# Four-layer graph network: adds moved to GpSimd, PSUM areas lent otherwise, and five tiles of the first product under way at once

### What is the reference?

```python
def gated(x, adj, theta, W_h, W_t, b_t, degree):      # layers 0 and 2
    norm = ((degree + 1e-06) ** (-0.5))[..., None]     # degree: sum(|adj|) in layer 0, sum(adj) in layer 2
    f_hom = einsum('bnd,de->bne', x, theta) * norm
    f_hom = einsum('bnm,bmd->bnd', adj, f_hom) * norm
    f_het = einsum('bnd,de->bne', x, W_h)
    gate = sigmoid(einsum('bnd,de->bne', x, W_t) + b_t)
    return elu(gate * f_hom + (1.0 - gate) * f_het)

def chain(h, adj, W, conv_w, conv_b):                  # layer 1
    curr = einsum('bni,oi->bno', h, W)
    adj_norm = adj / (adj.sum(axis=2, keepdims=True) + 1e-9)
    out = conv_w[0] * curr
    for k in range(1, 4):
        curr = einsum('bnm,bmo->bno', adj_norm, curr)
        out = out + conv_w[k] * curr
    out = out + conv_b[0]
    return where(out >= 0, out, 0.2 * out)

def last(x, adj, weight, bias):                        # layer 3
    return einsum('bnm,bmo->bno', adj, einsum('bni,io->bno', x, weight)) + bias

# x: (16, 1024, 256) f32, adj: (16, 1024, 1024) f32 of zeros and ones, per layer:
x = layernorm(x + layer(x, adj))
```

### What was edited?

The first product (place 0) advances five tiles together, in the three product banks and both `x_ps` banks; `own_bank` gives the map, and the tiles 5 to 7 follow singly. The turns for place 1 are made behind its tiles 5, 6 and 7 (two there) and not behind 3, 4, 5 and 6. The weight stages borrow other banks (`x_bank`, `logit_in`) and wait for other tiles of the step before. In place 0 the sum `mixed + side` is made by GpSimd (`add_side`). In the last product of the chain ScalarE scales the low half into a buffer (`last_low_sum`), VectorE adds the high half to `side`, and GpSimd adds the buffer (`add_low`). In place 1 the masks of the weight stage stand behind the low part of f, and the third residual of place 0 stands in the weight stage (after tile 6), the fourth at tile 0 of the product. In the diff, `pair_mixed` is the new name of `dve_mix`; pure renamings are left out.

```diff
-BEGUN_TOGETHER = (3, 3, 2, 2, 2, 2, 2, 2)
+BEGUN_TOGETHER = (5, 3, 2, 2, 2, 2, 2, 2)
+TURNS_BEHIND = ({5: (0,), 6: (1,), 7: (2, 3)}, {3: (0,), 4: (1,), 5: (2,), 6: (3,)})
...
+        def own_bank(step, stage, t):
+            if step.place == 0 and t < BEGUN_TOGETHER[0]:
+                return (product_ps[2], product_ps[0], product_ps[1], x_ps[0], x_ps[1])[t]
+            return product_ps[product_number(step, stage, t) % PRODUCT_BANKS]
...
-        def x_banks(step):
-            return x_ps + ([idle_bank(step, 1)] if step.gated else [logit_ps, idle_bank(step, 2)])
+            return own_bank(step, 0, t)
         def x_bank(step, t):
-            return x_banks(step)[t % len(x_banks(step))]
+            if step.gated:
+                return (x_ps[0], x_ps[1], idle_bank(step, 1))[t % 3]
+            return (x_ps[0], x_ps[1], logit_ps, idle_bank(step, 0 if t < 4 else 2))[t % 4]
+        def x_user_before(step, t):
+            return max((e for e in range(t) if x_bank(step, e) is x_bank(step, t)), default=None)
+        def logit_in(step, t):
+            return {1: idle_bank(step, 0), 3: idle_bank(step, 0), 5: idle_bank(step, 0),
+                    6: idle_bank(step, 2)}.get(t, logit_ps)
         def logit_bank(step, t):
-            return (logit_ps, idle_bank(step, 2))[t % 2][:, 0:D]
+            return logit_in(step, t)[:, 0:D]
+        def logit_user_before(step, t):
+            return max((e for e in range(t) if logit_in(step, e) is logit_in(step, t)), default=None)
...
         def residual_places(step):
             if step.layer == 0:
-                return ()
+                return (6,) if step.place else ()
             if step.before().layer == LAST:
...
+                if step.place == 1 and t < 2:
+                    pe.wait_ge(dve_last.sem, dve_last.at(step.before(), PRODUCT_BANKS + t + 1))
+                user = x_user_before(step, t)
+                if user is not None:
+                    pe.wait_ge(dve_f.sem, dve_f.at(step, user + 1))
                 elif t == 0 and step.before():
                     pe.wait_ge(dve_f.sem, dve_f.at(step.before(), T))
-                elif t == banks - 1 and step.before():
-                    pe.wait_ge(dve_last.sem, dve_last.at(step.before(), T - 1 if step.gated else T))
+                elif t >= 2 and step.before():
+                    for b in range(PRODUCT_BANKS):
+                        if x_bank(step, t) is idle_bank(step, b):
+                            pe.wait_ge(dve_last.sem, dve_last.at(step.before(), T - PRODUCT_BANKS + b + 1))
                 tile = slice(t * P, (t + 1) * P)
...
-                    if t >= 2:
-                        pe.wait_ge(dve_logit.sem, dve_logit.at(step, t - 1))
-                    elif t == 1 and step.before():
-                        pe.wait_ge(dve_last.sem, dve_last.at(step.before(), T))
+                    user = logit_user_before(step, t)
+                    if user is not None:
+                        pe.wait_ge(dve_logit.sem, dve_logit.at(step, user + 1))
+                    elif t and step.before():
...
+                if step.place == 0 and t >= PRODUCT_BANKS:
+                    together = BEGUN_TOGETHER[0]
+                    if t < together:
+                        pe.wait_ge(dve_f.sem, dve_f.at(step, T - together + t + 1))
+                    else:
+                        pe.wait_ge(dve_last.sem, dve_last.at(step, t - together + 1))
                     return
-                if stage == 0 and t == 2:
-                    if step.gated:
-                        pe.wait_ge(dve_logit.sem, dve_logit.at(step, T))
-                    return
+                if stage == 0 and t < PRODUCT_BANKS:
+                    bank = idle_bank(step, t)
+                    x_users = [e for e in range(T) if x_bank(step, e) is bank]
+                    logit_users = [e for e in range(T) if step.gated and logit_in(step, e) is bank]
+                    if x_users:
+                        pe.wait_ge(dve_f.sem, dve_f.at(step, x_users[-1] + 1))
+                    if logit_users:
+                        pe.wait_ge(dve_logit.sem, dve_logit.at(step, logit_users[-1] + 1))
+                    if x_users or logit_users:
+                        return
...
-                        if stage == step.last_stage and 3 <= t < 3 + PAIRS and after.layer != LAST:
-                            turn(after, t - 3)
+                        if stage == step.last_stage and after.layer != LAST:
+                            for u in turns_behind(step, t):
+                                turn(after, u)
...
+            def last_low_sum(step, t):
+                n = step.last_stage * T + t
+                act.wait_ge(pe_product.sem, pe_product.at(step, n + 1))
+                buffers = T - LOW_BUFFERS - 2
+                if t >= buffers:
+                    act.wait_ge(pool_last.sem, pool_last.at(step, t - buffers + 1))
+                else:
+                    act.wait_ge(dve_sum.sem, dve_sum.at(step, step.last_stage * T))
+                    if step.place > SLOTS:
+                        act.wait_ge(pool_last.sem, pool_last.at(step.before(), T))
+                nc.scalar.activation(last_low(t), whole_bank(step, step.last_stage, t)[:, D:2 * D], ACT.Copy,
+                                     scale=norms[:, step.slot, CONV + step.last_stage + 1, t:t + 1]
+                                     ).then_inc(act_low.sem, 1)
...
-                source = whole_bank(step, stage, t)
+                source = product_bank(step, stage, t)
                 n = stage * T + t
-                dve.wait_ge(pe_product.sem, pe_product.at(step, n + 1))
+                dve.wait_ge(act_low.sem, act_low.at(step, n + 1))
                 dve.wait_ge(dve_sum.sem, dve_sum.at(step, n - T + 1))
-                tap = norms[:, s, CONV + stage + 1, t:t + 1]
-                nc.vector.scalar_tensor_tensor(side[:, t, :], source[:, D:2 * D], tap,
-                                               side[:, t, :], ALU.mult, ALU.add).then_inc(dve_sum.sem, 1)
-                dve.wait_ge(dve_sum.sem, dve_sum.at(step, n + 1))
-                nc.vector.scalar_tensor_tensor(side[:, t, :], source[:, 0:D], tap,
+                nc.vector.scalar_tensor_tensor(side[:, t, :], source, norms[:, s, CONV + stage + 1, t:t + 1],
                                                side[:, t, :], ALU.mult, ALU.add).then_inc(dve_last.sem, 1)
...
                     dve.wait_ge(pool_gate.sem, pool_gate.at(step, u + 1))
...
-                if t % 2 == 1:
+                if t % 2 == 1 and step.place:
                     dve.wait_ge(dve_last.sem, dve_last.at(step, t + 1))
                     nc.vector.tensor_tensor(mixed[:, u % 2], mixed[:, u % 2], pair(side, u),
-                                            ALU.add).then_inc(dve_mix.sem, 1)
+                                            ALU.add).then_inc(pair_mixed.sem, 1)
 
...
-                    for tile in looked_at(step, False, t):
-                        mask(*tile)
+                    if step.place == 0:
+                        for tile in looked_at(step, False, t):
+                            mask(*tile)
                     if step.gated:
                         logits(step, t)
                     else:
                         dve.wait_ge(pe_x.sem, pe_x.at(step, t + 1))
                     remainder(step, 0, t, x_bank(step, t)[:, 0:D], norm_of(step, t) if step.gated else 1.0)
+                    if step.place == 1:
+                        for tile in looked_at(step, False, t):
+                            mask(*tile)
                     if step.place == 3 and t == SUMS_AFTER:
...
-                        if step.place == 1 and t in (0, 2):
-                            residual(before, 2 + t // 2)
+                        if step.place == 1 and t == 0:
+                            residual(before, 3)
                         read_last(step, t)
-                        if 3 <= t < 3 + PAIRS:
+                        for u in turns_behind(step, t):
                             if step.after().layer == LAST:
-                                part(FINAL[0], t - 3)
+                                part(FINAL[0], u)
                             else:
-                                turned(step.after(), t - 3)
+                                turned(step.after(), u)
...
+            def add_side(step, u):
+                pool.wait_ge(dve_last.sem, dve_last.at(step, 2 * u + 2))
+                pool.wait_ge(pool_gate.sem, pool_gate.at(step, u + 1))
+                nc.gpsimd.tensor_tensor(mixed[:, u % 2], mixed[:, u % 2], pair(side, u),
+                                        ALU.add).then_inc(pair_mixed.sem, 1)
...
+            def add_low(step, t):
+                pool.wait_ge(dve_last.sem, dve_last.at(step, t + 1))
+                nc.gpsimd.tensor_tensor(side[:, t, :], side[:, t, :], last_low(t), ALU.add).then_inc(pool_last.sem, 1)
...
                 if step.place == 0:
                     load_second(0)
```

(81 more changed lines are left out.)

11 lines of the change are left out of this document (6 added, 5 removed).

### What did one profiled run look like?

How to read it: one execution, slowest core, us unless ns; L and a number is a source line. 1 busy time by engine, 2 the same in 40 slices (tenths; PEclk the granted TensorE clock), 3 DMA queues, 4 the chain that set the end, 5 groups by cost and what they waited for, 6 DMA issues and landing times.

```text
span 309.0 us, 5135 instructions; the slowest of 8 cores (307.4 to 309.0 us)
## 1 busy us (share of the span) xinstructions
PE 288.1 (93%) x1736; PEld 255.0 (83%) x1736; DVE 231.9 (75%) x523; ACT 182.2 (59%) x400; POOL 116.4 (38%) x205
## 2 busy tenths in 40 slices
PE   2799898999989999998999999999999999999990
PEld 2688797889988888888778888889998998888990
DVE  0689289978996988799786679874788479984473
ACT  2689759895889574134554413586469862733531
POOL 0153626428621200017750001454223513876753
PEclk9999999999999999999999999999999999999998
DMA  6999999991000000000000000000000000000033
GB/s 183 302 336 337 341 297 327 322 290 43 2 1 2 0 0 0 2 1 0 2 1 0 0 3 0 0 2 0 2 0 3 1 0 3 0 0 2 21 152 106
DMA packets 6845, 23.84 MB, mean 77 GB/s; under 512 B 672, under 2 KB 1056, under 8 KB 6560
## 3 DMA queue, kind: packets, MB, share of 16 engines
q1 hardware_dynamic: 4608, 15.08, 15.2%
q0 software_dynamic: 2208, 8.39, 8.8%
HBM read 21.37 MB, written 2.10 MB: 76 GB/s over the span
## 4 chain that ended last, share of the span: by engine, by line
PE 61%; DVE 14%; DMA 8%; ACT 6%; issue 4%; POOL 3%; SPq 1%; DVEq 0%; POOLq 0%; ACTq 0%
PE product_ps L586 22%; PE product_ps L591 13%; PE product_ps L641 9%; PE x_ps L519 6%; DMA adj<-in_adj_t 4%; DMA stage_adj<-in_adj_rows 4%; PE product_ps L519 2%; PE turn_ps L476 2%; PE logit_ps L533 2%; PE product_ps L533 2%; DVE xt_lo L1057 2%; ACT f_parts L771 1%; PE x_ps L677 1%; DVE mixed L1182 1%; DVE y L1219 1%
## 5 line engine op out<-in xcount | busy, mean ns | idle before, releaser
L586 PE MATMUL product_ps<-f_parts,adj 128*128 128x512 f32 x384 | 90.3, 392 | 0.9 <-DVE gate L1129 0.7
L586 PEld LDWEIGHTS product_ps<-f_parts,adj 128*128 128x128 f32 x384 | 71.2, 188 | 16.1 <-DVE gate L1129 1.1
L591 PE MATMUL product_ps<-f_parts,adj 128*128 128x256 f32 x512 | 66.9, 286 | 1.0 <-DMA adj<-in_adj_t 0.7
L591 PEld LDWEIGHTS product_ps<-f_parts,adj 128*128 128x128 f32 x512 | 62.8, 191 | 2.2 <-issue 1.0
L1373 POOL TENSOR_SCALAR rstd<-mean_var 128x2 f32<-128x2 f32 x31 | 8.0, 259 | 131.8 <-DVE mean_var L1234 126.8
L842 ACT ACTIVATE x<-y,shift,rstd 128x256 f32<-128x256 f32 x62 | 33.8, 593 | 33.7 <-POOL shift L1379 33.6
L733 ACT ACTIVATE xt_hi<-turn_ps 128x512 fp32r<-128x512 f32 x24 | 14.1, 595 | 40.5 <-PE turn_ps L476 40.5
L641 PE MATMUL product_ps<-adj,f_parts 128*128 128x512 f32 (+1 forms) x160 | 30.5, 348 | 0.2 <-DVE f_parts L1063 0.2
L641 PEld LDWEIGHTS product_ps<-adj,f_parts 128*128 128x128 f32 x160 | 25.6, 190 | 4.2 <-DVE f_parts L1063 0.6
L854 ACT ACTIVATE gate<-product_ps,norms 128x256 f32<-128x256 f32 x32 | 14.6, 470 | 20.8 <-PE product_ps L586 20.6
L519 PE MATMUL x_ps<-w_hi,xt_hi 128*128 128x512 f32 (+1 forms) x64 | 24.6, 385 | 2.2 <-DVE w_lo L1240 2.0
(11 more groups left out here) (146 smaller groups left out, 617.4 us busy)
## 6 DMA issues: line engine op xcount, KB each, us to landing
stage_adj<-in_adj_rows SPq DMA_DIRECT2D x16, 512.0 KB, 9.0
adj<-in_adj_t POOLq DMA_DIRECT2D x8, 512.0 KB, 9.6
adj<-in_adj_t POOLq DMA_DIRECT2D x2, 2048.0 KB, 14.5
x<-in_x SPq DMA_DIRECT2D x4, 512.0 KB, 6.5
stage_adj<-in_late SPq DMA_DIRECT2D x1, 1024.0 KB, 6.7
out<-x SPq DMA_DIRECT2D x1, 1024.0 KB, 3.9
out<-x SPq DMA_DIRECT2D x3, 256.0 KB, 2.2
gate<-in_wide SPq DMA_DIRECT2D x1, 512.0 KB, 6.4
```

The source lines that it names most:

```text
L586: last = nc.tensor.matmul(whole_bank(step, stage, t), block, f, start=m == 0, stop=m == T - 1)
L591: last = nc.tensor.matmul(product_bank(step, stage, t), block, f, start=(m == 0 and part is f_hi), stop=(m == T - 1 and part is f_lo))
```

### What were the times without the change?

| | |
|---|---|
| time, median of 3 runs | 310.36 us (310.24 to 310.64) |
| the profiled execution's own time | 310.77 us |
| its span on the slowest core | 309.0 us (the cores: 307.4 to 309.0) |
| PE busy | 288.1 us, 93% |
| DVE busy | 231.9 us, 75% |
| ACT busy | 182.2 us, 59% |
| POOL busy | 116.4 us, 38% |
| DMA issues, adj, second slot | 2 of 2048 KB, 14.5 us to landing |

### Did it help?

Run time went up by 1.7%.

The changed kernel is slower. The ratio of its time to that of the kernel before is 1.0174, with a 95% interval of 1.0149 to 1.0199. On the 310.57 us of the kernel before (median of 8 runs) that is 5.4 us, or 316.0 us.

A forecast was written before the change was run, and what follows sets the result against it. TensorE, busy 93% of the span, was taken as the bound, with VectorE's backlog from 40 to 70 us deciding the sign. Second product about 3 us late, 1.8 us given back: plus 1 us, 311.2 us, range 308.0 to 313.6.

The forecast's parts named there:

- where the stall would stand: Before place 1's weight stage: TensorE's turn of pair 3 needs pair 1's bank; 2.9 us of gains lost, about 1 us more.
- ScalarE's exponential, row sums and high parts slip: Around place 1's weight stage: ScalarE gets its last turned pair later, so these items run about 2 us later.
- the first term: Turns for place 1: pair 1 turned near 52 us, so the weight stage starts at about 52.5, not 49.5 us.
- the moved residual: Weight stage of place 1: the third residual adds 3 us of VectorE's work ahead of the second product's first read.
- 1.5 us from five tiles: First product: five tiles under way fill TensorE's waits for adj, about 1.5 us idle in the first 48 matmuls.
- 1.8 us given back by the chain's two waits: Chain's weight stages: waits of 1.0 and 0.8 us should go, giving back 1.8 us of the second product's lateness.
- The strongest other side: Place 0: four adds (2.8 us) off VectorE keep ScalarE and second product on time, 307.2 us; chance of over 0.2% faster 0.34.
- the three waits of 3.2 us: TensorE's waits of 1.4 us at place 1's second logit tile and 1.0 and 0.8 us at the chain's weight stages, saved.

### Why was the prediction right in its direction and wrong in its size?

The prediction was plus 1 us, 311.2 us, with a range of 308.0 to 313.6. The measured ratio of 1.0174 makes it 316.0 us, above the range.

**Main cause: the transposed tiles of the next step come too late in VectorE's list, and both TensorE and ScalarE stand until they come.** On core 0 TensorE stood 4.98 us ahead of the transpose ("turn") of the last pair of tiles and ScalarE 4.66 us behind it, where the kernel before has no such wait; from there ScalarE had no gap until 70 us, and the second product began 5.22 us late (72.66 against 67.44 us). With the turns put back behind tiles 3 to 6 of the first product, and nothing else changed, the ratio fell from 1.0174 to 1.0076: this is 1.0 of the 1.74%. The next part is the third and fourth residual of the first step, moved so that both stand ahead of VectorE's first read of the second product, where only one did before: with turns and the four adds of GpSimd already put back the ratio was 1.0058, and with the residuals put back as well 1.0014 (0.9996 to 1.0032), which is the kernel before within the measurement, so they are 0.4%. The adds are the least certain part: put back alone they gave 1.0120, 0.5% less, of which the traces show 0.6 us (0.2%); put back on top of the early turns they gave 0.2%, which is within the intervals.

**Right: where the stall would stand.** The prediction said that the turn of the last pair waits for an earlier one in VectorE's list, ahead of the whole weight stage, and that the saved idle time is lost by it. TensorE stood at exactly that turn.

**Wrong: how long it would be, and what ScalarE loses by it.** Two terms of the sum were mis-sized. The first is "pair 1 is turned near 52 us, so the weight stage starts at about 52.5", 3 us later than before: pair 1 was turned at 53.10 us and the stage began at 54.60, 5.69 us later on core 0 and 4.64 us on core 1. The second is that ScalarE's exponential, row sums and high parts slip "by about 2 us": they slipped by 5.4 us (the exponential of pair 2 from 50.07 to 55.48 us, the next row sum from 51.78 to 57.20). The second product was forecast 3 us late. It was 5.22 us late, when TensorE was through with the weight stage, and the turn behind its fourth tile was 6.48 us late, at the end of a chain that runs from 55 to 72 us mostly through ScalarE.

Two things were missing in the first term. The prediction let VectorE's instructions keep their lengths beside GpSimd's adds; the instruction `y<-expo,y` in the first two residuals took 1.28 and 1.79 us and not 0.69, together 1.69 us more. The Trainium skill, page "SBUF — State Buffer", section "SBUF: two separate sides", says that VectorE and GpSimd take a shared pair of ports by an exclusive lock, for a VectorE instruction with two SBUF inputs against a GpSimd instruction that reads SBUF. This case agrees on which instructions collide: with an add from 48.70 to 49.95 us, the VectorE instruction that starts at 48.71 ends at 50.50, 0.55 us behind the add; the reads of the product, which take one input from PSUM, keep their 0.48 us. The section also gives the ports to the one that starts first, and there one row differs: with the turns put back alone, a VectorE instruction whose row starts at 43.14 us, 0.67 us ahead of an add, still ended 0.56 us behind it and took 2.53 us. With the adds back on VectorE and nothing else changed, pair 1 was turned at 52.81 us, only 0.29 us sooner, so the adds are the smaller part of this term. The rest of it is the order: seven reads, two residuals and two masks stand ahead of pair 1's turn, where there were five reads and one residual before (its turn was at 44.74 us).

The other missing thing was the clock. After the wait TensorE ran at 0.50 of full speed, and the weight stage with the turn ahead of it took 18.82 us, against 17.43 with the wait filled by 38 unused matmuls. But this did not set the time: with the wait filled the ratio was 1.0173, ScalarE went on at 55.13 us in place of 54.99, and the fourth tile of the second product began at 80.70 or 80.58 us. What was on the path is the turn itself, 1.11 us and not 0.66.

**Right in kind, too small: the moved residual.** The prediction put 3 us of VectorE's work ahead of the first read of the second product and made the product "about 3 us late". It started 5.22 us late, and the turn behind its fourth tile was 6.48 us late. With turns and adds put back the wait at the fourth tile was 2.43 us and the clock behind it 0.70; with the residuals also put back the wait was 0.20 us and the clock 1.00, and the ratio went from 1.0058 to 1.0014. The prediction folded this term into the stall; it was a cost of its own.

**Wrong: 1.5 us from five tiles.** TensorE's waits for adj (1.1 us on core 0) are gone, but a wait of 1.14 us for the lent bank is new, which the prediction left out: the first five tiles were done at 40.59 us, and at 41.85 before with one turn of 0.35 us among them, so 0.9 us was saved and not 1.5. Its 0.12 us for a matmul is also less than the rows that it cites show (22 in 3.23 us, 0.147 each); 16 between two turns took 2.00 us, 0.125 each. And as all five tiles end together, VectorE's first read came 2.90 us later (39.84 against 36.94 us). With three tiles and the early turns the ratio was 1.0042, with five and the early turns 1.0076, in overlapping intervals: no gain is seen, and perhaps a loss.

**Right in kind: 1.8 us given back by the chain's two waits.** Both waits (0.81 and 0.96 us on core 0) are gone. The lateness falls from 6.48 us behind the fourth tile of the second product to 4.84 us at the first product of place 2 and to 3.68 us at that of place 3, and 0.69 us comes back within place 3, so 2.1 us are given back in the end. GpSimd has eight more adds of some 0.74 us in each chain step and comes late to its next items. On core 0 its first addition for place 3 (`side<-f_parts`) starts at 149.11 us, against 143.08 before:

```profile
147.48 1.66 POOL L1433 TENSOR_TENSOR norms<-norms,minus_half 128x8 f32<-128x8 f32 x1
149.11 1.29 POOL L1475 TENSOR_TENSOR side<-f_parts 128x512 f32<-128x512 f32 x1
...
153.71 0.24 POOL L1451 TENSOR_SCALAR rstd<-mean_var 128x2 f32<-128x2 f32 x1
```

The statistics behind it (L1451) come at 153.71 us and came at 148.34 us, the normalisation on ScalarE and the low halves behind that follow, and TensorE's wait for `gate` is 1.7 us in place of 0.7. With turns, adds and residuals of place 0 put back, the same shows without the late start: 1.10 us late at the first product of place 2, 0.13 us early at that of place 3, 0.50 us late at the weight stage of place 4. That it was the chain's adds was read from the traces only; no run moved them back.

**The strongest other side** was that VectorE's relief by four adds would keep all on time, for 307.2 us. That figure takes off the three waits of 3.2 us only; with the 1.5 us of idle time that it also names, its sum would be 305.7. VectorE's relief was 2.8 us in its own work, and it was paid for in stretched instructions (1.69 us) and in waiting for the add and the exponential (0.62 and 0.71 us at the first residual); with the adds back on VectorE and the turns as late as in the changed kernel, the ratio was 1.0120 and not 1.0174.

Left open: what the adds cost to better than 0.3%; what the lower clock would cost if VectorE and ScalarE did not set the pace, since with the wait filled it fell again at 80 us behind a longer wait; and what the lent areas and the chain's adds bring or cost each by itself.

### What carries over to other kernels?

Where one engine has an unbroken list behind the busy engine, a gain on the busy one must first be walked through that list: write down when each item would run, and look for the item that the busy engine, or a third engine, needs before it can go on. Work that must feed the next stage (here a turn) goes ahead of work that nobody waits for yet (a residual), and a step that needs a buffer of two steps earlier is not put right behind it. Moving elementwise work from VectorE to GpSimd was no relief here, where VectorE's neighbours in time read two operands from SBUF (ratio 1.0174 with the four adds on GpSimd, 1.0120 with them on VectorE).

### What was not expected of the hardware?

- A VectorE instruction of 0.69 us (two SBUF inputs, 128x512) took 1.28, 1.79 and 2.53 us beside GpSimd adds of the same size, and one GpSimd add took 1.25 to 1.32 us where VectorE's own takes 0.69. The kernel before has one such too: `y<-expo,y` took 1.68 us at 70.17 us, beside GpSimd's adds for `side`.
- TensorE's clock came back low after some waits of over 2 us and not after others of the same length. In the changed kernel it was 0.50 from 50 to 54 us around the wait of 4.98 us, and 1.00 behind one of 1.69 us. With turns and adds put back, all eight cores waited 2.43 to 2.52 us at the fourth tile of the second product, in one execution; on five of them the 16 matmuls behind it took 3.12 to 3.67 us, on three 2.18. Here are cores 2 and 3:

```profile
77.17 3.67 PE L638 MATMUL product_ps<-f_parts,adj 128*128 128x256 f32 x16 [2.44 <-DVE mixed L1249]
```

```profile
76.88 2.18 PE L638 MATMUL product_ps<-f_parts,adj 128*128 128x256 f32 x16 [2.43 <-DVE mixed L1249]
```

- Keeping TensorE busy with 38 unused matmuls held the clock at 1.00 through that stretch and changed the time of the kernel by nothing; it fell to 0.71 behind the next long wait, at 80 us.
